# Pair-attention layers: single-bank scores and paired maxima, two key tiles of products at a time; resampler work in 64-row form

## What was changed

In `attention`, long and short, the eight PSUM banks are shared out anew: three single banks for scores (0 to 2), the accumulator (3), and two slots of two banks for maxima and the turned output. Each half of a step (512 columns) has its own bank, its own exponential and its own count; the two banks of a pair of maxima are read by one reduction. In the long attention the products of two key tiles come together every second step. In the resampler the row of ones and the row of maxima become 64 rows (the others zero), and the two halves of the partial sums are added by VectorE and GpSimd before one product for each head takes their sum over partitions, where there were two.

```diff
@@ resampler
-        SUMS = NSTEP - 1
+        SUMS = NSTEP
...
-        ones_b = sb(st, "ones_b", [EA + 1, P], BF16)
+        ones_b = sb(st, "ones_b", [P, P], BF16)
...
-                        for t in range(2):
-                            for hh in range(2):
-                                mm = pe.matmul(psum[EA * hh:EA * (hh + 1), bank, 0:S], ones_f[:, :], psumm[:, x % 2, hh, t, :],
-                                               start=(t == 0), stop=(t == 1))
+                        for hh in range(2):
+                            mm = pe.matmul(psum[EA * hh:EA * (hh + 1), bank, 0:S], ones_f[:, :], psumm[:, x % 2, hh, 0, :],
+                                           start=True, stop=True)
...
-                        pe.matmul(psum[0:n, slot + hh, 0:len(own) * S].rearrange("p (t n) -> p t n", n=S), ones_b[EA * hh:EA * hh + 1, 0:n],
-                                  srow[EA * hh:EA * hh + 1, u % 2, :].unsqueeze(1).to_broadcast([1, len(own), S]), start=True, stop=False)
+                        rows = slice(EA * hh, EA * (hh + 1))
+                        pe.matmul(psum[0:n, slot + hh, 0:len(own) * S].rearrange("p (t n) -> p t n", n=S), ones_b[rows, 0:n],
+                                  srow[rows, u % 2, :].unsqueeze(1).to_broadcast([EA, len(own), S]), start=True, stop=False)
...
+                    if s == NSTEP - 1:
+                        dve.wait_ge(summed1, SUMS * u + s)
+                        dve.tensor_tensor(psumm[:, u % 2, 1, 0, :], psumm[:, u % 2, 1, 0, :], psumm[:, u % 2, 1, 1, :],
+                                          ALU.add).then_inc(summed1, 1)
@@ attention
-            pv_at = [3, 3] + [t + 2 for t in range(2, KT)]
+            pv_at = [3, 3, 5, 5, 7, 7, 9, 9, 11, 11, 13, 13, 14]
...
-        MB, MBANKS, AB = 4, 3, 7
+        SBANKS, AB, MB, MSLOTS = 3, 3, 4, 2
...
+        def score_bank(*use):
+            return score_use[use] % SBANKS
+
+        def wait_score_bank(eng, *use):
+
+            n = score_use[use] - SBANKS
+            if n >= 0:
+                if what[n][0] == "row":
+                    eng.wait_ge(shift_ready, 2 * (what[n][1] + 1))
                 else:
-                    eng.wait_ge(exp_done, n + 1)
+                    eng.wait_ge(exp_done, 2 * what[n][1] + what[n][2] + 1)
+
+        def max_banks(*use):
+            return MB + 2 * (max_use[use] % MSLOTS)
...
-                    wait(pe, max_read, n - MBANKS + 2)
+                    wait(pe, max_read, n - MSLOTS + 1)
...
-                    wait_slot(pe, ("step", s))
+                    wait_score_bank(pe, "step", s, 0)
+                    wait_score_bank(pe, "step", s, 1)
                     for j in range(2):
                         for hh in range(2):
                             rows = slice(64 * hh, 64 * hh + R0 + ROWS)
-                            mm = pe.matmul(psum[0:n, slot(("step", s)) + hh, j * S:(j + 1) * S], kst[rows, u % RING, j, k:k + n],
+                            mm = pe.matmul(psum[0:n, score_bank("step", s, hh), j * S:(j + 1) * S], kst[rows, u % RING, j, k:k + n],
                                            qst[rows, u % RING, j, :], start=True, stop=True)
-                    mm.then_inc(scored, 1)
+                            if j == 1:
+                                mm.then_inc(scored, 1)
...
-                        act.wait_ge(scored, s + 1)
-
                         wait(act, pv_done, s - NP + 1)
-                        act.activation(probs[0:n, s % NP, :], psum[0:n, slot(("step", s)):slot(("step", s)) + 2, :].rearrange("p a n -> p (a n)"),
-                                       ACT.Exp, scale=HD ** -0.5).then_inc(exp_done, 1)
+                        for hh in range(2):
+                            act.wait_ge(scored, 2 * s + hh + 1)
+                            act.activation(probs[0:n, s % NP, 2 * S * hh:2 * S * (hh + 1)], psum[0:n, score_bank("step", s, hh), :],
+                                           ACT.Exp, scale=HD ** -0.5).then_inc(exp_done, 1)
...
-                        for hh in range(2):
-                            dve.tensor_reduce(mp[:, u % 2, 2 * j + qt, hh, c:c + 1], psum[:, bank(n + hh), 0:cut[c + 1] - cut[c]],
-                                              op=ALU.max, axis=AX.X).then_inc(max_read, 1)
+                        dve.tensor_reduce(mp[:, u % 2, 2 * j + qt, :, c], psum[:, bank:bank + 2, 0:cut[c + 1] - cut[c]],
+                                          op=ALU.max, axis=AX.X).then_inc(max_read, 1)
```

More of the change, by code:

```diff
@@ L200, in build_program @@
     summed1 = sem("summed1")
+    rows_cleared = sem("rows_cleared")
     with nc.Block() as block:
@@ L411, in _ @@
                 def _(pool):
+                    pool.memset(ones_b[:, :], 0.0).then_inc(rows_cleared, 1)
                     pool.memset(mbs[:, 1, :], 0.0).then_inc(bias_rows_made, 1)
@@ L419, in _ @@
                     dve.memset(ones_f[:, :], 1.0)
-                    dve.memset(ones_b[:, :], 1.0)
+                    dve.wait_ge(rows_cleared, 1)
+                    for hh in range(2):
+                        dve.memset(ones_b[EA * hh:EA * hh + 1, :], 1.0)
                     dve.tensor_scalar(scl[:, :], condT[:, :], 1.0, vecs[:, 0:1], ALU.add, ALU.mult).then_inc(mod_step, 1)
@@ L462, in resampler @@
         nm = sb(st, "nm", [P, 2, QT, EA + 1], BF16)
-        srow = sb(st, "srow", [EA + 1, 2, S], BF16)
+        srow = sb(st, "srow", [P, 2, S], BF16)
         yraw = sb(st, "yraw", [P, 2, S])
@@ L698, in aux @@
                     elif kind == "rows":
-                        act.activation(srow[:, x % 2, :], psum[0:EA + 1, bank, 0:S], ACT.Copy).then_inc(aux_read, 1)
+                        if x == 0:
+                            act.wait_ge(rows_cleared, 1)
+                        act.activation(srow[0:EA + 1, x % 2, :], psum[0:EA + 1, bank, 0:S], ACT.Copy).then_inc(aux_read, 1)
                     elif kind == "sum":
@@ L860, in mask_row @@
                     pool.tensor_scalar(mb[:, b % 2, :], mk[:, b % 2, :], MASKED, None, ALU.mult).then_inc(bias_rows_made, 1)
+                pool.memset(srow[:, :, :], 0.0).then_inc(rows_cleared, 1)
                 root(0)
@@ L878, in _ @@
                             pool.tensor_tensor(to, to, probs[0:n, g % NP, 0, 0:len(own), :], ALU.add).then_inc(summed, 1)
+                        if s == NSTEP - 1:
+                            pool.wait_ge(summed, SUMS * u + s)
+                            pool.tensor_tensor(psumm[:, u % 2, 0, 0, :], psumm[:, u % 2, 0, 0, :], psumm[:, u % 2, 0, 1, :],
+                                               ALU.add).then_inc(summed, 1)
                     if b + 1 < B:
@@ L1060, in attention, with take @@
         turn_o_at = {KT * u + TURN_O_AT: u for u in range(UNITS)}
-        order = [("row", 0)]
+        score_use, what, = {}, []
+        def take(*use):
+            score_use[use] = len(what)
+            what.append(use)
+        take("row", 0)
         for s in range(STEPS):
-            order.append(("step", s))
+            take("step", s, 0)
+            take("step", s, 1)
             if s in turn_at:
-                order.append(("row", turn_at[s]))
-        place = {what: n for n, what in enumerate(order)}
-        uses, count = {}, 0
+                take("row", turn_at[s])
+        max_use = {}
         for u, g in max_first:
-            uses["max", u, g], count = count, count + 2
+            max_use["max", u, g] = len(max_use)
         for s in range(LAST + 1):
             for u, g in max_at[s] if s < STEPS else ():
-                uses["max", u, g], count = count, count + 2
+                max_use["max", u, g] = len(max_use)
             if s in turn_o_at:
[L1077 to L1090, removed]
-                else:
-                    eng.wait_ge(exp_done, n + 1)
+                max_use["o", turn_o_at[s]] = len(max_use)
+        def score_bank(*use):
[5 more added lines that the diff above has]
+                    eng.wait_ge(shift_ready, 2 * (what[n][1] + 1))
+                else:
+                    eng.wait_ge(exp_done, 2 * what[n][1] + what[n][2] + 1)
+        def max_banks(*use):
+            return MB + 2 * (max_use[use] % MSLOTS)
         k_units = k_dram.rearrange("(h d) s b n -> h (d s) b n" if long else "(h d) s (b n) -> h (d s) b n", h=H, b=B)
@@ L1103, in _ @@
                     loads = ring_loaded[r]
-                    wait(sp, scored, KT * (u - RING + 1))
+                    wait(sp, scored, 2 * KT * (u - RING + 1))
                     for hh in range(2):
@@ L1115, in max_pair @@
                 def max_pair(u, g):
-                    r, n = u % RING, uses["max", u, g]
+                    r, n, bank = u % RING, max_use["max", u, g], max_banks("max", u, g)
                     if g == 0:
                         pe.wait_ge(ring_loaded[r], 16 * LOADS * (u // RING + 1))
-                    wait(pe, max_read, n - MBANKS + 2)
+                    wait(pe, max_read, n - MSLOTS + 1)
                     if long:
@@ L1125, in max_pair @@
```

(33 more changed lines are left out.)

## What the kernel has to compute

```python
def _attn(q, k, v, mask):
    scores = jnp.einsum('bqhd,bkhd->bhqk', q, k) / np.float32(np.sqrt(HD))
    scores = jnp.where(mask[:, None, None, :], jnp.float32(-jnp.inf), scores)
    w = jax.nn.softmax(scores, axis=-1)
    return jnp.einsum('bhqk,bkhd->bqhd', w, v)
...
for i in range(NL):            # NL = 6
    ...
    q = _rope(q.reshape(B, L, H, HD)); k = _rope(k.reshape(B, L, H, HD))
    a = _attn(q, k, v, src_mask).reshape(B, L, D) @ so_w[i].T
    x = x + a
    ...
    k = _rope((context @ ck_w[i].T).reshape(B, LC, H, HD))   # 1601 keys
    a = _attn(q, k, v, ctx_mask).reshape(B, L, D) @ co_w[i].T
    x = x + a
    ...
# resampler: heads of 64, keys are the context and the latents
logits = jnp.einsum('bhqd,bhkd->bhqk', q * attn_scale, k * attn_scale)
w = jax.nn.softmax(logits.astype(jnp.float32), axis=-1)
out = jnp.einsum('bhqk,bhkd->bqhd', w, v)
```

## The kernel as it stood

| | before |
|---|---|
| time, median of three | 4957.55 us |
| the profiled execution, its own time | 4946.98 us |
| its span | 4945.1 us |
| granted TensorE clock, mean | 0.893 |
| PE busy | 3896.0 us (79%) |
| DVE busy | 3035.0 us (61%) |
| ACT busy | 2597.4 us (53%) |
| POOL busy | 707.3 us (14%) |

### Profiler output for the unedited kernel

The page is one execution under the profiler, slowest core; times in us unless marked ns, Lnnn a source line. Parts: engine busy times, 40 slices in busy tenths (PEclk is TensorE's granted clock), DMA queues, the critical chain, the costliest instruction groups (busy, mean ns, idle before and its releaser), DMA issues. The chain is left out here.

```text
span 4945.1 us, 85898 instructions
## 1 busy us (share of the span) xinstructions
PE 3896.0 (79%) x33100; PEld 1804.5 (36%) x33100; DVE 3035.0 (61%) x6224; ACT 2597.4 (53%) x3523; POOL 707.3 (14%) x702
## 2 busy tenths in 40 slices
PE   5999999967955886768866887668866787668879
PEld 3555555533623223322233223322233223332246
DVE  4555555553155994579744894569845895569911
ACT  3555555534242773547743674547734575537732
POOL 2323232220013001110013001120013000130000
PEclk9999999978977997879977998779978899779989
DMA  1000000011014121232124121142123221141100
GB/s 50 4 9 4 9 5 1 1 53 71 20 61 113 42 49 48 63 92 45 30 69 113 35 49 31 52 116 48 35 69 96 47 49 29 56 120 42 42 25 24
DMA packets 238815, 237.05 MB, mean 48 GB/s; under 512 B 23438, under 2 KB 209482, under 8 KB 237258
## 3 DMA queue, kind: packets, MB, share of 16 engines
q1 hardware_dynamic: 238410, 231.48, 18.1%
HBM read 137.55 MB, written 93.43 MB: 47 GB/s over the span
## 5 line engine op out<-in xcount | busy, mean ns | idle before, releaser
L1220 ACT ACTIVATE probs<-psum 128x1024 f32<-128x1024 f32 x1472 | 1468.7, 1024 | 547.4 <-PE psum L1156 537.0
L1235 DVE TENSOR_REDUCE mp<-psum 128x1 f32<-128x400 f32 (+1 forms) x3072 | 1602.3, 569 | 185.9 <-PE psum L1126 158.0
L1126 PE MATMUL psum<-kst,qst 57*128 57x400 bf16 (+1 forms) x3072 | 548.7, 352 | 372.3 <-DVE mp L1235 298.2
L1169 PE MATMUL psum<-probs,v_ctx 128*9 128x256 f32 (+1 forms) x9984 | 763.1, 385 | 1.5 <-ACT probs L1220 1.5
L1156 PE MATMUL psum<-qst,kst 57*128 57x256 bf16 (+1 forms) x5888 | 603.4, 285 | 55.7 <-ACT probs L1220 43.1
L771 DVE TENSOR_REDUCE mp<-psum 128x2 f32<-128x928 f32 (+1 forms) x256 | 287.5, 1123 | 290.5 <-PE psum L608 290.4
L310 POOL TENSOR_SCALAR rstd<-mv 128x2 f32<-128x2 f32 x84 | 18.9, 226 | 2927.4 <-DVE mv L336 2927.2
L728 ACT ACTIVATE probs<-psum 128x1024 f32<-128x1024 f32 (+1 forms) x256 | 248.3, 970 | 350.6 <-PE psum L633 349.2
L1156 PEld LDWEIGHTS psum<-qst,kst 57*128 57x128 bf16 (+1 forms) x5888 | 182.0, 97 | 665.1 <-issue 416.4
L1204 ACT ACTIVATE qst<-psum 1x512 bf16<-1x512 f32 x416 | 241.4, 580 | 298.8 <-PE psum L1142 293.7
L1248 DVE TENSOR_REDUCE nm<-psum 128x2 bf16<-128x512 f32 x448 | 290.1, 692 | 171.6 <-PE psum L1133 169.2
(11 more groups left out here) (190 smaller groups left out, 4875.5 us busy)
## 6 DMA issues: line engine op xcount, KB each, us to landing
kst<-k_ctx_parts SPq DMA_DIRECT2D x192, 350.2 KB
qst<-q_parts SPq DMA_DIRECT2D x416, 56.0 KB
k_ctx_parts<-hi_layers SPq DMA_DIRECT2D x72, 300.0 KB, 4.0
k_ctx_parts<-mid_layers SPq DMA_DIRECT2D x72, 200.0 KB, 3.5
kst<-k_self_parts SPq DMA_DIRECT2D x192, 56.0 KB
q_parts<-hi_layers SPq DMA_DIRECT2D x24, 384.0 KB, 2.6
l_moe_w<-in_L_w SPq DMA_DIRECT2D x32, 256.0 KB, 2.6
W<-in_layers SPq DMA_DIRECT2D x7, 1155.0 KB
```

The source lines that it names most:

```text
L1126: mm = pe.matmul(psum[:, bank(n + hh), 0:cut[c + 1] - cut[c]], qst[rows, r, j, qt * P:(qt + 1) * P], kst[rows, r, j, cut[c]:cut[c + 1]], s ...
L1169: mm = pe.matmul(psum[VW * c:VW * c + VC, AB, 0:S], v[0:n, b, t, 4 * quad + c, :], probs[0:n, m % NP, (2 * hh + j) * S:(2 * hh + j + 1) * ...
L1220: act.activation(probs[0:n, s % NP, :], psum[0:n, slot(("step", s)):slot(("step", s)) + 2, :].rearrange("p a n -> p (a n)"), ACT.Exp, scal ...
L1235: dve.tensor_reduce(mp[:, u % 2, 2 * j + qt, hh, c:c + 1], psum[:, bank(n + hh), 0:cut[c + 1] - cut[c]], op=ALU.max, axis=AX.X).then_inc(m ...
```

## Timing with the edit

Run time went up by 1.8%.

| | before | after |
|---|---|---|
| median in the comparison | 4960.35 us (4 runs) | 5047.14 us (5029.28 to 5057.8, 4 runs) |
| ratio | | 1.0183, 95% interval 1.016 to 1.0206 |
| span of the profiled execution | 4945.1 us | 5045.6 us |
| granted TensorE clock, mean | 0.893 | 0.896 |
| PE / DVE / ACT busy | 3896.0 / 3035.0 / 2597.4 us | 3801.3 / 2905.0 / 2724.5 us |

What follows compares the result with a forecast made beforehand. The prediction took VectorE, then after the change ScalarE, to bound the long attentions, and TensorE the resampler. Long attentions -85, resampler -12 and short attentions +20 gave -77 us, so 4880 us, between 4770 and 5010.

Steps and rivals of the forecast that it cites:

- VectorE sets the pace: Long attentions before the change: VectorE, busy 232.47 of 250 us, was taken as the limit at 18.4 us a unit.
- the forecast 1.1 to 1.7: Long attentions: pairing the reductions over 16 pairs would save VectorE 1.1 to 1.7 us a unit.
- The second: Long attentions: ScalarE becomes the limit, 15.9 us of work plus 1.2 us of waiting; 17.5 us a unit was given.
- The wait for the block itself: Long attentions: two tiles' products precede every second step's scores; ScalarE waits 0.2 us there, 1.2 us a unit.
- The side that the prediction gave 27%: Long attentions: tighter score banks and product blocks starve ScalarE; 19.2 us a unit, ending near 5040 us; slower, chance 0.27.
- 20 were said: Seven short attentions: a loss of up to 37 us over 112 units, partly hidden, taken as 20 us.
- the third of a microsecond a unit that was forecast: Seven short attentions: ScalarE's work grows by a third of a microsecond a unit.
- two terms: Resampler: two fewer sum products save 8 us over 32 units; the 64-row shift may gain a few us; 12 us counted.

## Afterwards

### Why the prediction was wrong

**The main cause of the slowdown is the grouping of the products two key tiles at a time.** Put alone into the kernel before it cost 162 us (5120.5 for 4958.5). Taken alone out of the kernel after it gave back 95 us (4952.3 for 5047.1, the latter beside another set of runs of before that differ from the first by 2 us), which is the whole slowdown. The two figures differ, so the parts of the change do not simply add up. TensorE works in the order of its program. Sixteen product instructions of 1.05 us stand as one block ahead of the next scores and the next pair of maxima. In the kernel after, ScalarE idles 0.41 to 0.64 us behind five of the six blocks of a unit (a unit is one batch and four heads, 13 key tiles; there are 96 in the long attentions), and 0.15 us behind the sixth, soon after it has written the negated maxima; VectorE idles about 0.5 us behind a block. The Trainium skill says in "PSUM — Partial Sum Buffer", section "Engine vs sequencer instructions", that matmuls start and complete in program order. The trace agrees as to the starts: behind the block that begins at 2249.25 us in the kernel after, the scores start 0.99 us after its first product and 0.31 us after its last. Neither VectorE nor ScalarE has slack to win that time back: in a steady step of the kernel before, scores, pair and products take 1.04 us, ScalarE's exponential 1.02, VectorE's two reductions 1.04.

**The step that failed first: "VectorE sets the pace", so that its saving is a saving of time.** It was read from a busy share of 93%. With VectorE's work in the kernel before cut by 1.3 us a unit (maxima over 360 columns for 400) and nothing else, the unit fell by 0.28 us, from 18.31 to 18.03. The steady step stayed at 1.04 us; the 0.28 us came out of ScalarE's waits behind the steps with two pairs of maxima and behind the block, 4.11 to 3.81 us a unit. In such a steady step TensorE shows no idle time either, so that its own order may be what sets the 1.04 us; no run took work off TensorE, and that part is argued and not shown. The paired reduction did save what was said in VectorE's work (1602.3 to 1472.1 us, 1.36 us a unit, against the forecast 1.1 to 1.7), and no gain from it is to be seen in the time; it was not run alone.

**The second: the new unit was put at ScalarE's work plus one kind of wait, 15.9 + 1.2 us and a little, 17.5 us.** (The two terms give 17.1; the rest had no term of its own.) The unit measured 19.71. ScalarE's work came out a little under the forecast (19.71 - 4.36 = 15.35 us a unit; two halves in a row take 1.09 us where 1.13 were put), but it idled 4.36 us and not 1.6. The kernel before had 4.11 us of such waits already, at fixed places of the unit: 0.82 us at tile 1 and 1.09 at tile 10, each behind a step with two pairs of maxima; 0.41 at tile 4, behind a block of two tiles' products; and 1.68 at tile 5, behind two pairs and the turned output. The prediction left those out, as if an engine that becomes the longest had no waits of its own. With the products put back to one tile at a time, 3.32 us of them were still there. The wait for the block itself was named and sized at 0.2 us a time; in the kernel after ScalarE waited 0.41 to 0.64 us at tiles 1, 4, 6, 8 and 10. Of that, grouping added 1.04 us a unit on balance, close to the 1.2 that were said, so that the old waits are the larger term that was missing. With the grouping put alone into the kernel before, the waits were 0.56 to 1.62 us at tiles 1, 6, 8 and 10, and reached VectorE too.

**The side that the prediction gave 27%** was this: banks and blocks together starve ScalarE at each step, 19.2 us a unit instead of 18.4, ending near 5040 us. The blocks are that mechanism, and the number is nearly met (5047.1 us), in part by luck: the unit rose by 1.4 us and not by 0.8 (18.31 to 19.71), and the resampler, at 25 us more gain than said, made up for a part of that. The time lies above the stated range of 4770 to 5010 us.

**The three single banks** cost less. Scores wait for the first half of the step before, which makes a loop of 1.21 us where the old round took 1.04. With the blocks gone, TensorE still idles 212.5 us for ScalarE ahead of the scores (43.1 before), and the long attentions take 13.6 us more than before. That is split exponential, banks and paired maxima together, of which the split alone costs 14.6 us in the old banks. How banks and paired maxima share the rest was not measured one by one; if the costs add up, their sum is about nothing.

**The short attentions** took 19.3 us more where 20 were said, and that agreement is in part luck. ScalarE's exponentials did gain the third of a microsecond a unit that was forecast (2.04 to 2.38 us). But in the units that ran wholly at the upper clock level (granted clock 1.00), the time from one unit to the next rose only from 4.35 to 4.45 us, by estimate 11 us over 112 units, and with the exponential split alone in the kernel before it was 4.40. The mean granted clock of the seven was 0.79 before and 0.76 after, and 0.76 with the split alone, whose short attentions took 19.1 us more. Two kernels that left the short attentions as before took 9.8 and 6.5 us more in them (the second on another chip), at 0.77 and 0.78. How much of the rest belongs to the change is not shown.

**The resampler** gained three times as much as forecast, 36.8 us instead of 12. The direction was right and two terms were too small. Neither of its two edits was run alone, so what follows is worked out from the traces and argued. The start of the first attention moved by that much, and the buffers' first clearing shows it too, from the tile's rows before and after:

```profile
L1530 DVE MEMSET kst<- x1: 4061/4061/4061, 1035.5 to 1035.5; 128x4803 f32 x1
```

```profile
L1550 DVE MEMSET kst<- x1: 4061/4061/4061, 998.8 to 998.8; 128x4803 f32 x1
```

The timeline of TensorE before, and then after, around the product of ones and maxima (L624, then L628):

```profile
500.34 0.39 PE L624 MATMUL psum<-srow,ones_b 1*128 1x512 bf16 x2
500.66 0.37 PE L608 MATMUL psum<-kb,qb 64*128 64x464 bf16 x2
```

```profile
500.94 0.39 PE L628 MATMUL psum<-srow,ones_b 64*128 64x512 bf16 x2
501.17 0.36 PE L611 MATMUL psum<-kb,qb 64*128 64x464 bf16 x2
```

With one row the pair of maxima, in 64-row form, started 0.32 us after it; with 64 rows 0.23 us. Over 200 to 900 us the mean of all such steps is 0.347 and 0.276 us, which is 18 us over 256 steps. The Trainium skill says in "TensorEngine Tiling (Array Packing)", section "Key Properties", that changing the tiling mode drains TensorE; the trace is in line with it, as the same 512 columns let the next products start 0.09 us earlier when the form stays. And the sums' products now take 0.22 us a unit from the first start to the last where they took 0.65, 14 us over 32 units and not 8: the forecast took two instructions of 0.13 us off a unit, and the trace has four fewer (8, then 4). The rest of the gain, 5 us, was not traced. Nor were the 12.5 us between the attentions.

### What to carry to other kernels

When three engines go round in one loop with hardly a gap in the steady step, the one with the highest busy share need not be the limit: ask of each what a microsecond less of it would give, by the steady round and by the waits at fixed places. In an engine that works in the order of its program, do not gather small pieces into a block longer than the lead of what stands behind it; saved changes of form are worth less than a consumer kept fed, unless the consumers have slack, and a group that is in the old schedule already shows a price (here 0.41 us of ScalarE's time behind the one block of two tiles' products that the kernel before had in each unit). A new longest engine keeps waits of its own: add the measured waits to its work before you call the sum the new time (here 15.35 us of work and 4.36 of waits, where 4.11 had been there before).

### What the runs showed of the hardware that was not expected

- A pair of products with one row cost TensorE more than a pair with 64 rows of the same 512 columns, when a 64-row pair of 464 columns follows: 0.320 us (116 times) against 0.226 us (121 times) from its start to the start of the next.
- An exponential of 512 columns is shown with 596 ns, but two that follow each other directly take 1.08 us, and one of 1024 takes 1.02. In sums of busy time the split costs 0.09 us a step in the kernel after (1598.6 less 1468.7 us, over 1472 steps), where ScalarE waits between most steps, and 0.05 us when it alone is put into the kernel before (1544.8 us), where the exponentials mostly follow without a gap.
